# Node maximum by spread far values and one fused instruction, gathers written out, guard moved forward

## The chip, the cores and the metric

The kernel runs on one core of one Trainium2 chip. The number is the device time of one execution in microseconds (us). Before the change it was 7248.17 us (median of three runs, 7239.38 to 7265.98).

## The reference, cut to what matters

The reference is a chain of four graph attention (or convolution) layers and four feed-forward layers on 3125 nodes with 256 features. The edges of a layer are given as pairs of node numbers. What the change touches is how an edge layer is computed. The first layer has four heads and no maximum; the guard replaces a weight that is not a number by 0:

```python
h = x @ Wh
alpha_src, alpha_dst = h @ a1, h @ a2
s = alpha_src[src] + alpha_dst[dst]
e = jnp.exp(-jax.nn.leaky_relu(s, ALPHA))
e = jnp.where(jnp.isnan(e), 0.0, e)
rowsum = segment_sum(e, src)
hp = segment_sum(e[:, None] * h[dst], src)
...
```

The third layer (twice, one head) and the router of the fourth (four heads) use a softmax over the edges of a node, with its maximum:

```python
e = jax.nn.leaky_relu(el[src] + er[dst], NEG_SLOPE)
emax = jax.ops.segment_max(e, dst, num_segments=n)
ex = jnp.exp(e - emax[dst])
denom = jax.ops.segment_sum(ex, dst, num_segments=n)
alpha = ex / denom[dst]
out = jax.ops.segment_sum(hp[src] * alpha[:, None], dst, num_segments=n)
```

## The kernel before

The nodes lie in 25 tiles of 128. The edges are sorted into slots by the tile of their near node: a column holds up to 128 edges of one tile, and a group is two columns (`G = 2`). `edge_pass` runs over the groups. Each engine has its own program, a loop whose turn is ten groups (`U = 10`), with ten buffers of everything. Semaphores order the engines, and the order within an engine is written out by hand: `body(it, j)` calls the parts with an offset, so that `ahead(rate, it, j + 3)` does the rating of the group that is three ahead of the one being summed.

For group g the steps are these. POOL gathers the rows of the far nodes from a table in HBM, 128 rows an instruction, two a group (L702). It takes their numbers from the small tile `IDX`, which ACT copies out of `other` (L719), and it waits for that copy and for the sum of group g - 10, whose buffer it reuses. DVE makes the selection S, edges x nodes, by comparing each edge's node number with 0 to 127 (L992). PE transposes S (L836), ACT copies the transpose to ST (L725). PE multiplies ST with the near values (`rate`, L820), DVE adds the far values (L914), takes the leaky maximum (L919), ACT the exponential (`weigh`, L739 or L742). The gathered rows are scaled by the weights (ACT L748 or L756, DVE L901), PE sums them per node with S (`add_up`, L804), and DVE adds the sum to `acc` (L871, L881, or L886 and L889).

With `guard`, DVE takes the maximum of the weights with 0 (L897) just ahead of its scaling; ACT's scaling `scale_half` waits for it.

With a softmax, more is done per group. The far values are shifted to be positive (`shift_far`, L977) into FAR. The greatest far value of each node of the tile is needed:

- one head: ACT scales both columns of S by FAR (`values`, L767), PE transposes the two products into `psV` (L828), DVE reduces them by maximum (`find_best`, L936);
- four heads: ACT scales the first column of S four times (L767), DVE scales the second and takes the maximum of both in four instructions (`join`, L984), PE transposes four tiles, and DVE reduces 4 x 128.

From the maximum DVE makes the node's new base (L942, L947, L959), its drop (L965) and stores it (`keep_base`, L971); L953 copies the near values beside the base (`copy_near`), since `rate` gives both to PE at once (L820).

At the start of a turn DVE and PE load the numbers of the tiles of the turn's groups from memory into registers (`tile_ids`, L427). In the passes without a softmax both load 20, in those with one DVE loads 14 and PE none.

`program` calls `edge_pass` five times: without a softmax with four heads and the guard (260 values a row, 210 groups) and with two heads (258 values, 210 groups); with a softmax twice with one head (257 values, 220 groups) and once with four heads (20 values, 160 groups). `edge_filter` (L2200) gathers in the same way (L2247 with the index copy L2264, 256 values, 210 groups). Each call is a stage of its own, with a barrier of all engines ahead of it.

## Time and profile before

| | us |
|---|---|
| median of three runs | 7248.17 |
| profiled execution, whole | 7243.76 |
| its span | 7242.0 |
| PE busy | 5010.0 (69%) |
| DVE busy | 3953.7 (55%) |
| POOL busy | 3509.2 (48%) |
| ACT busy | 2703.9 (37%) |

The profile is of one execution. Busy time is the time in which an engine has an instruction running; two that overlap count once. A matmul on f32 data has two records, each with a weight load of its own (PEld); a transpose has one. The granted clock is the share of 2.4 GHz that TensorE was given: 1.00 is 2.4 GHz and 0.50 is 1.2 GHz, and a value between is a mix of the two over the stretch. The shares are averages over stages with different limits, so they say little about one pass.

### The profile page before, as it was taken

What the parts mean: (1) busy time and instruction counts of PE and PEld (TensorE: products, weight loads), DVE (VectorE), ACT (ScalarE), POOL (GpSimd) and SP (SyncE); (2) the same over time, 40 slices, a digit from 0 to 9 for tenths busy, and PEclk for the clock granted to TensorE, in tenths of its full rate; (3) what the DMA queues carried; (4) which work ended last, traced back from release to release, by engine and by line L of the source; (5) the groups of instructions that cost most, each with busy time, mean ns of one, the idle gap of its engine ahead of it and who ended that gap; (6) DMA issues with size and microseconds to landing.
All of it is one profiled execution on the core that took longest, in us unless ns stands there. A gap on an engine that the chain in (4) does not pass through costs nothing. (4 is left out here: it accounts for less than half of the span.)

```text
span 7242.0 us, 110774 instructions
## 1 busy us (share of the span) xinstructions
PE 5010.0 (69%) x21971; PEld 3849.4 (53%) x21972; DVE 3953.7 (55%) x15345; ACT 2703.9 (37%) x9118; POOL 3509.2 (48%) x3631
## 2 busy tenths in 40 slices
PE   0102777399788618983888688817689987888698
PEld 0001666266466516772666466616356654777576
DVE  6612666433366641114888688762357743998622
ACT  0001555322244402222777477701321142555321
POOL 3676766577277527604777376500057710554100
PEclk9955878699887759996888788859789995555599
DMA  4113334000133325542334333400044410000000
GB/s 186 36 39 50 96 91 88 15 10 10 44 104 103 78 80 168 178 152 81 98 96 94 71 98 96 83 9 12 14 110 130 131 26 6 6 5 5 17 12 18
DMA packets 399874, 497.10 MB, mean 69 GB/s; under 512 B 213760, under 2 KB 308155, under 8 KB 398620
## 3 DMA queue, kind: packets, MB, share of 16 engines
q0 software_dynamic: 150976, 312.71, 18.2%
q1 hardware_dynamic: 240156, 168.36, 8.1%
q10 hardware_dynamic: 8640, 14.97, 0.5%
q14 instruction: 75, 0.61, 0.0%
q8 instruction: 27, 0.44, 0.0%
HBM read 423.65 MB, written 72.12 MB: 68 GB/s over the span
## 5 line engine op out<-in xcount | busy, mean ns | idle before, releaser
L702 POOL DMA_INDIRECT e_ROWS<-table,e_IDX x2040 | 1985.9, 973 | 1118.6 <-ACT e_IDX L719 541.6
L804 PE MATMUL e_psO<-e_ROWS,e_S 128*128 128x257 f32 (+3 forms) x4080 | 1307.7, 450 | 102.3 <-ACT e_ROWS L756 50.7
L804 PEld LDWEIGHTS e_psO<-e_ROWS,e_S 128*128 128x128 f32 x4080 | 852.7, 242 | 194.2 <-DVE acc L871 70.3
L836 PE MATMUL e_psS<-ident,e_S 128*128 128x128 f32 x2040 | 507.0, 339 | 523.4 <-DVE e_S L992 352.0
L2247 POOL DMA_INDIRECT e_ROWS<-table,e_IDX x420 | 400.5, 954 | 631.0 <-ACT e_IDX L2264 526.2
L836 PEld LDWEIGHTS e_psS<-ident,e_S 128*128 128x128 f32 x2040 | 302.4, 172 | 667.6 <-DVE e_S L992 394.6
L725 ACT ACTIVATE e_ST<-e_psS 128x256 f32<-128x256 f32 x1020 | 386.1, 379 | 661.8 <-PE e_psS L836 659.5
L767 ACT ACTIVATE e_VAL<-e_S,e_FAR 128x128 f32<-128x128 f32 x1520 | 508.0, 392 | 297.7 <-DVE e_FAR L977 295.6
L820 PEld LDWEIGHTS e_psZ<-e_NB,e_ST 128*128 128x128 f32 x2400 | 417.4, 246 | 259.6 <-issue 184.4
L1513 PE MATMUL m_psA<-XT,m_W 128*128 x1440 | 408.1, 441 | 195.6 <-DMA m_W<-in_fw 132.7
L820 PE MATMUL e_psZ<-e_NB,e_ST 128*128 128x2 f32 (+1 forms) x2400 | 440.9, 290 | 132.0 <-DVE e_NB L959 65.7
L1576 DVE SCALAR_TENSOR_TENSOR X<-m_psB,gates,X 128x256 f32 x275 | 133.1, 484 | 680.9 <-PE m_psB L1537 666.5
L177 POOL DMA_INDIRECT src_table<-src_rec,src_row x391 | 381.9, 977 | 214.3 <-issue 118.1
L177 POOL DMA_INDIRECT dst_table<-dst_rec,dst_row x391 | 390.0, 998 | 180.5 <-issue 118.0
L828 PE MATMUL e_psV<-ident,e_VAL 128*128 128x128 f32 x1520 | 371.2, 360 | 142.1 <-ACT e_VAL L767 128.9
L871 DVE TENSOR_TENSOR acc<-e_psO,acc 128x260 f32 (+1 forms) x840 | 358.1, 426 | 185.0 <-PE e_psO L804 121.3
L756 ACT ACTIVATE e_ROWS<-e_ROWS 128x64 f32<-128x64 f32 (+1 forms) x1260 | 369.4, 356 | 207.8 <-DVE e_ROWS L897 206.7
L1513 PEld LDWEIGHTS m_psA<-XT,m_W 128*128 128x128 f32 x1440 | 272.8, 193 | 327.1 <-issue 222.0
L748 ACT ACTIVATE e_ROWS<-e_ROWS 128x256 f32<-128x256 f32 x880 | 394.3, 496 | 0.6
L828 PEld LDWEIGHTS e_psV<-ident,e_VAL 128*128 128x128 f32 x1520 | 245.3, 182 | 221.0 <-ACT e_VAL L767 150.8
L1553 ACT ACTIVATE m_H<-m_psA,m_B 128x640 f32<-128x640 f32 x180 | 142.7, 793 | 505.6 <-PE m_psA L1513 490.9
L936 DVE TENSOR_REDUCE e_best<-e_psV 128x1 f32<-128x256 f32 (+1 forms) x600 | 296.3, 494 | 38.6 <-PE e_psV L828 38.4
(425 smaller groups left out, 9831.3 us busy)
## 6 DMA issues: line engine op xcount, KB each, us to landing
m_W<-in_mW SPq DMA_DIRECT2D x64, 1024.0 KB, 5.6
e_ROWS<-table,e_IDX POOLq DMA_INDIRECT x2460
src_table<-os_fill ACTq DMA_DIRECT2D x20, 693.0 KB
e_FE<-src_table SPq DMA_DIRECT2D x210, 64.0 KB
src_rec<-in_attr SPq DMA_DIRECT2D x3, 3234.0 KB
rows<-pt_zeros SPq DMA_DIRECT2D x4, 2048.0 KB, 13.9
m_XR<-rows SPq DMA_DIRECT2D x32, 256.0 KB
results<-m_Y SPq DMA_DIRECT2D x32, 256.0 KB, 2.2
```

Of the source, the lines that this page charges most:

```text
L177: pool.indirect_dma_start(out=self.table, out_offset=bass.IndirectOffsetOnAxis(ap=self.row[0:here, c:c + 1], axis=0), in_=self.rec[0:here, ...
L702: pool.indirect_dma_start(out=ROWS[:, v, i, :], out_offset=None, in_=table, in_offset=bass.IndirectOffsetOnAxis(ap=IDX[:, v, i:i + 1], axi ...
L725: act.activation(ST[:, v, :, :], psS[:, v % 2, 0:G * P].rearrange("p (i n) -> p i n", n=P), ACT.Copy)\
L748: ins = act.activation(ROWS[:, v, i, 0:hd], ROWS[:, v, i, 0:hd], ACT.Copy, scale=ROWS[:, v, i, hd:tw])
L756: ins = act.activation(ROWS[:, v, 1, part], ROWS[:, v, 1, part], ACT.Copy, scale=ROWS[:, v, 1, h * f1 + hd:(h + 1) * f1])
L767: ins = act.activation(VAL[:, v, i, h, :], S[:, v, i, :], ACT.Copy, scale=FAR[:, v, i, h:h + 1])
L804: ins = pe.matmul(psO[:, v % 2, i % each, 0:tw], S[:, v, i, :], ROWS[:, v, i, :], start=(shared or i == 0), stop=(shared or i == G - 1))
L820: ins = pe.matmul(zeta(v)[:, i, :], ST[:, v, i, :], rhs, start=True, stop=True)
L828: ins = pe.transpose(psV[:, v % 2, n * P:(n + 1) * P], VAL[:, v, i, h, :], k.ident[:])
L836: ins = pe.transpose(psS[:, v % 2, i * P:(i + 1) * P], S[:, v, i, :], k.ident[:])
L1513: ins = pe.matmul(psA[:, n % 2, half, 0:HALF], w[:, i, c * P:(c + 1) * P], src(i, half), start=(i == 0), stop=(i == ks - 1))
L2247: pool.indirect_dma_start(out=ROWS[:, v, i, :], out_offset=None, in_=table, in_offset=bass.IndirectOffsetOnAxis(ap=IDX[:, v, i:i + 1], axi ...
```

## The change

It has four parts.

1. Gathers. `IDX` and ACT's copies go. POOL's loop is written out for all groups, and each gather takes its numbers straight from `other`. POOL now waits for `summed` alone, and in the first pass for the tables of slots.
2. Maximum per node. `values` and `join` go. PE spreads the far values: a matmul with FAR, broadcast to 128 columns, as weights and the identity as the moving operand puts each edge's far value into all 128 partitions of `psV`, 128 columns for each head and each of the two columns. DVE multiplies that with ST and takes the maximum over the 256 edges in one `tensor_tensor_reduce` a head, which also writes the products to `MASKED`. With four heads `psV` is used in two pieces of two heads each. `shift_far` is one group earlier with one head.
3. `copy_near` moves from DVE to ACT, which loads ten tile numbers a turn for it. `keep_base` is a tensor_tensor in place of a tensor_scalar.
4. Guard. The maximum with 0 becomes `keep_numbers`, first in DVE's body.

```diff
@@ edge_pass, POOL
-                pool.wait_ge(q["idx_made"], 1 + g + 1)
-                need(pool, q["summed"], it, j - (U - 1))
+            for g in range(n_loop * U):
+                v = g % U
+                if slots is not None and g in (0, U):
+                    pool.wait_ge(noted, 1 + (2 if g == 0 else 2 * len(pieces)))
+                if g >= U:
+                    pool.wait_ge(q["summed"], 1 + g - (U - 1))
                 pool.nop(nofuse=True)
                 for i in range(G):
+                    c = g * G + i
-                                            in_offset=bass.IndirectOffsetOnAxis(ap=IDX[:, v, i:i + 1], axis=0))\
+                                            in_offset=bass.IndirectOffsetOnAxis(ap=other[:, c:c + 1], axis=0))\
...
@@ edge_pass, ACT
-            def values(it, j):
-                act.wait_ge(q["far_made"], 1 + g + 1)
-                act.wait_ge(q["sel"], 1 + g + 1)
-                for i in range(G - 1 if joined else G):
-                    for h in range(na):
-                        ins = act.activation(VAL[:, v, i, h, :], S[:, v, i, :], ACT.Copy, scale=FAR[:, v, i, h:h + 1])
+            def copy_near(it, j, tile):
+                v = j % U
+                need(act, q["rated"], it, j - (U - 1))
+                act.activation(NB[:, v, 0, :], near[:, ds(tile, 1), :].squeeze(1), ACT.Copy).then_inc(q["near_made"], 1)
...
@@ edge_pass, PE
-            def turn_values(it, j):
-                pe.wait_ge(q["joined" if joined else "val"], 1 + g + 1)
-                need(pe, q["best_made"], it, j - 1)
-                for n, (i, h) in enumerate(turned):
-                    ins = pe.transpose(psV[:, v % 2, n * P:(n + 1) * P], VAL[:, v, i, h, :], k.ident[:])
+            def spread_far(it, j):
+                g, v = it * U + j, j % U
+                pe.wait_ge(q["far_made"], 1 + g + 1)
+                for n in range(pieces_v):
+                    need_piece(pe, it, j, n)
+                    for a in range(heads_v):
+                        h = n * heads_v + a
+                        for i in range(G):
+                            at = (a * G + i) * P
+                            ins = pe.matmul(psV[:, bank(v, n), at:at + P], FAR[:, v, i, h:h + 1].broadcast_to([P, P]),
+                                            k.ident[:], start=True, stop=True)
+                    ins.then_inc(q["val_t"], 1)
...
@@ edge_pass, DVE
-                w = ROWS[:, v, :, hd:tw:f1]
                 if guard:
-
-                    dve.tensor_scalar(w, w, 0.0, None, ALU.max).then_inc(q["guarded"], 1)
                     dve.wait_ge(q["guarded"], 1 + g + 1)
...
             def find_best(it, j):
                 g, v = it * U + j, j % U
-                dve.wait_ge(q["val_t"], 1 + g + 1)
-                flat = psV[:, v % 2, 0:len(turned) * P]
-                dve.tensor_reduce(best[:, v, :], flat.rearrange("p (a e) -> p a e", a=na), AX.X, ALU.max)\
-                   .then_inc(q["best_made"], 1)
+                dve.wait_ge(q["sel_out"], 1 + g + 1)
+                here = ST[:, v, :, :].rearrange("p i e -> p (i e)")
+                for n in range(pieces_v):
+                    dve.wait_ge(q["val_t"], 1 + g * pieces_v + n + 1)
+                    need_piece(dve, it, j, n)
+                    dve.nop(nofuse=True)
+                    for a in range(heads_v):
+                        h = n * heads_v + a
+                        ins = dve.tensor_tensor_reduce(MASKED[:, bank(v, n), a, :],
+                                                       psV[:, bank(v, n), a * (G * P):(a + 1) * (G * P)],
+                                                       here, 1.0, 0.0, ALU.mult, ALU.max, best[:, v, h:h + 1])
+                    ins.then_inc(q["best_made"], 1)
...
-                dve.tensor_scalar(col(base, tile), NB[:, v, 1, :], 0.0, None, ALU.add).then_inc(q["base_kept"], 1)
+                dve.tensor_tensor(col(base, tile), NB[:, v, 1, :], NB[:, v, 1, :], ALU.max).then_inc(q["base_kept"], 1)
...
-            def join(it, j):
-                for h in range(na):
-                    ins = dve.scalar_tensor_tensor(out=VAL[:, v, 1, h, :], in0=S[:, v, 1, :],
-                                                   scalar=FAR[:, v, 1, h:h + 1], in1=VAL[:, v, 0, h, :],
-                                                   op0=ALU.mult, op1=ALU.max)
...
                 if softmax is None:
+                    if guard:
+                        ahead(keep_numbers, it, j + 1)
                     ahead(add_near, it, j + 2)
```

`edge_filter` gets part 1 in the same form.

The next rows are DVE's order in the softmax pass with four heads, from the leaky maximum to the sum of the maximum and the near values. Before:

```order
L919 SCALAR_TENSOR_TENSOR e_z<-e_z 128x8
L982 REGISTER_ALU
L984 SCALAR_TENSOR_TENSOR e_VAL<-e_S,e_FAR,e_VAL 128x128 x4
L925 TENSOR_TENSOR e_z<-e_z,e_psZ 128x8
L936 TENSOR_REDUCE e_best<-e_psV 128x4
L953 ISA
L953 TENSOR_SCALAR e_NB<-near 128x4
L942 TENSOR_TENSOR e_sumt<-e_best,near 128x4
```

and after:

```order
L923 SCALAR_TENSOR_TENSOR e_z<-e_z 128x8
L929 TENSOR_TENSOR e_z<-e_z,e_psZ 128x8
L946 ISA e_MASKED,e_best<-e_psV,e_ST 128x256
L946 ISA e_best 128x1
L946 ISA e_MASKED,e_best<-e_psV,e_ST 128x256
L946 ISA e_best 128x1
L946 ISA e_MASKED,e_best<-e_psV,e_ST 128x256
L946 ISA e_best 128x1
L946 ISA e_MASKED,e_best<-e_psV,e_ST 128x256
L946 ISA e_best 128x1
L954 ISA
L954 TENSOR_TENSOR e_sumt<-e_best,near 128x4
```

The four joins (L984), the reduction and the copy are gone; in their place stand four fused instructions over 256 elements, each with a second instruction that writes the maximum of one head.

The following rows are PE's order in one body of the same pass (`e_psO` is the sum, `e_psS` the transposed selection, `e_psZ` the rating). Before:

```order
L804 MATMUL e_psO<-e_ROWS,e_S 128x20 x2
L828 MATMUL e_psV<-ident,e_VAL 128x128 x4
L833 REGISTER_ALU
L836 MATMUL e_psS<-ident,e_S 128x128 x2
L820 MATMUL e_psZ<-e_NB,e_ST 128x8 x2
```

and after:

```order
L800 MATMUL e_psO<-e_ROWS,e_S 128x20 x2
L690 REGISTER_ALU
L828 MATMUL e_psV<-ident,e_FAR 128x128 x4
L690 REGISTER_ALU
L828 MATMUL e_psV<-ident,e_FAR 128x128 x4
L834 REGISTER_ALU
L837 MATMUL e_psS<-ident,e_S 128x128 x2
L816 MATMUL e_psZ<-e_NB,e_ST 128x8 x2
```

Four transposes became two pieces of four matmuls; the place in the body is the same.

Last, DVE's order in one body of the first pass. Before:

```order
L914 TENSOR_TENSOR e_z<-e_psZ,e_ROWS 128x8
L992 ISA
L992 TENSOR_TENSOR e_S<-iota,src_local 128x256
L919 SCALAR_TENSOR_TENSOR e_z<-e_z 128x8
L897 TENSOR_SCALAR e_ROWS<-e_ROWS 128x8
L901 TENSOR_TENSOR e_ROWS<-e_ROWS 128x4x64
```

and after:

```order
L907 TENSOR_SCALAR e_ROWS<-e_ROWS 128x8
L918 TENSOR_TENSOR e_z<-e_psZ,e_ROWS 128x8
L990 ISA
L990 TENSOR_TENSOR e_S<-iota,src_local 128x256
L923 SCALAR_TENSOR_TENSOR e_z<-e_z 128x8
L899 TENSOR_TENSOR e_ROWS<-e_ROWS 128x4x64
```

The guard moved from the fifth place to the first.

## Rows read from the trace of the kernel before

**Rows 1.** Windows, one per gathering pass: us, each engine's busy time, granted clock, DMA.

```profile
684.00:1269.00 585.00, 440.98 (x2074) 363.54 (x2074) 391.97 (x1454) 325.21 (x1449) 387.72 (x400) 0.80 0.37 91
1963.00:2498.00 535.00, 429.70 (x2067) 341.30 (x2067) 344.46 (x1240) 250.60 (x1028) 400.09 (x412) 0.81 0.42 102
3413.00:4004.00 591.00, 497.89 (x2594) 396.18 (x2594) 484.47 (x2809) 451.79 (x1724) 407.07 (x425) 0.88 0.42 95
...
5293.00:5821.00 528.00, 497.52 (x2076) 329.23 (x2076) 366.10 (x826) 98.23 (x414) 399.90 (x420) 0.98 0.51 129
6173.00:6789.00 616.00, 510.85 (x2180) 448.99 (x2178) 558.92 (x2960) 325.69 (x1228) 294.70 (x300) 0.50 0.07 5
```

**Rows 2.** Timeline of POOL: start, duration, engine, line, [idle before]; scatter, gather.

```profile
241.13 0.96 POOL L177 DMA_INDIRECT src_table<-src_rec,src_row  x1 [0.30 <-issue]
...
2207.08 0.95 POOL L702 DMA_INDIRECT e_ROWS<-table,e_IDX  x1 [0.30 <-issue]
```

**Rows 3.** Timeline of DVE in the first softmax pass with one head.

```profile
3622.42 0.42 DVE L936 TENSOR_REDUCE e_best<-e_psV 128x1 f32<-128x256 f32 x1
...
3622.88 0.16 DVE L942 TENSOR_TENSOR e_sumt<-e_best,near 128x1 f32<-128x1 f32 x1
...
3624.73 0.42 DVE L936 TENSOR_REDUCE e_best<-e_psV 128x1 f32<-128x256 f32 x1
```

**Rows 4.** Timeline of DVE in the softmax pass with four heads.

```profile
6423.12 1.14 DVE L984 SCALAR_TENSOR_TENSOR e_VAL<-e_S,e_FAR,e_VAL 128x128 f32<-128x128 f32 x4
...
6424.18 0.15 DVE L925 TENSOR_TENSOR e_z<-e_z,e_psZ 128x8 f32<-128x8 f32 x1
6424.25 0.69 DVE L936 TENSOR_REDUCE e_best<-e_psV 128x4 f32<-128x512 f32 x1
...
6424.97 0.16 DVE L942 TENSOR_TENSOR e_sumt<-e_best,near 128x4 f32<-128x4 f32 x1
...
6426.79 1.14 DVE L984 SCALAR_TENSOR_TENSOR e_VAL<-e_S,e_FAR,e_VAL 128x128 f32<-128x128 f32 x4
```

**Rows 5.** Windows (granted clock behind POOL's busy time), and one stream of PE.

```profile
3526.00:3528.00 2.00, 2.00 (x7) 1.52 (x7) 1.47 (x10) 1.67 (x8) 1.23 (x2) 0.50 0.42 95
3528.00:3530.00 2.00, 2.00 (x16) 1.81 (x15) 1.53 (x7) 1.35 (x7) 1.61 (x2) 0.98 0.35 103
...
1360.00:1361.00 1.00, 1.00 (x8) 1.00 (x8) 1.00 (x4) 0.45 (x2) 0.89 (x1) 0.70 0.03 1
...
1376.63 4.54 PE L1303 MATMUL k_psH<-k_XS,k_W 128*128 128x128 f32 x20
```

**Rows 6.** DVE timeline, first pass; the high clock, then the low.

```profile
920.62 0.15 DVE L914 TENSOR_TENSOR e_z<-e_psZ,e_ROWS 128x8 f32<-128x8 f32 x1
...
921.10 0.17 DVE L897 TENSOR_SCALAR e_ROWS<-e_ROWS 128x8 f32<-128x8 f32 x1
...
922.01 1.00 DVE L871 TENSOR_TENSOR acc<-e_psO,acc 128x260 f32 x2 [0.28 <-PE e_psO L804]
...
689.18 0.47 DVE L901 TENSOR_TENSOR e_ROWS<-e_ROWS 128x256 f32<-128x256 f32 x1
...
692.19 0.47 DVE L901 TENSOR_TENSOR e_ROWS<-e_ROWS 128x256 f32<-128x256 f32 x1
```

**Rows 7.** Timeline of POOL and DVE in the pass with four heads.

```profile
6425.67 0.94 POOL L702 DMA_INDIRECT e_ROWS<-table,e_IDX  x1 [1.38 <-ACT e_IDX L719]
...
6426.27 0.33 DVE L971 TENSOR_SCALAR base<-e_NB 128x4 f32 x1
```

**Rows 8.** Timeline of DVE with an accumulator, in the stage that ranks tokens.

```profile
4903.81 0.48 DVE L2051 TENSOR_SCALAR_CACHE_REDUCE p_cmp<-p_row,p_sc 128x256 f32<-128x256 f32 x1
4904.21 0.09 DVE L2051 DVE_READ_ACCUMULATOR p_cmp<-p_row,p_sc 128x1 f32 x1
4904.21 0.35 DVE L2053 SCALAR_TENSOR_TENSOR p_cmp<-p_row,p_sc,p_low 128x128 f32<-128x128 f32 x1
```

**Rows 9.** Groups of instructions: busy us, mean ns of one, idle before; the scan.

```profile
L317 DVE TENSOR_TENSOR_SCAN or_rank<-or_ones_m,or_start,or_hit 128x256 f32<-128x256 f32 x25 | 19.5, 779 | 3.0
```

104 lines of the change are left out of this document (38 added, 66 removed).

## The prediction

> **What bounds the kernel now.** I read the stretches of the gathering passes first, each from its first to its last accumulation [rows 1]. The change touches six of them. In the order of the program they are the first attention pass (585 us, 210 groups of two columns), the second (535 us, 210 groups), the two softmax passes with one head (591 us, 220 groups; the second of them, 594 us, reads the same), the edge filter (528 us, 210 groups) and the softmax pass with four heads (616 us, 160 groups). All six together are 3,449 of 7,242 us; nothing outside them is edited.
>
> Then the timeline of POOL alone [rows 2]. One gather takes 0.95 us and the next starts 0.30 us behind it: 1.25 us a gather, 2.50 us a group, 25.0 us for one turn of the loop (10 groups). The scatters of an earlier stage, which are already written out without a loop, keep the same 0.30 us. So 1.25 us is a floor that writing the gathers out will not lower. Against it stand 27.9 us a turn in the first pass (585/21), 25.5 in the second (535/21), 26.9 in the one-head softmax passes (591/22), 25.1 in the edge filter (528/21) and 38.5 in the four-head pass (616/16). The second pass and the filter are at the floor; the other four are paced by something else.
>
> The timeline of DVE says by what. In a one-head softmax pass one body takes 2.31 us from one reduction (L936) to the next, and DVE starts something all the time [rows 3]: it is full. ACT is nearly full as well, but it waits for DVE, not DVE for it. In the four-head pass a body takes 3.67 us from one group of joins (L984) to the next, again without a gap on DVE [rows 4]. A turn is longer than ten bodies, since at its end DVE and PE load their tile numbers into registers. PE then runs dry, and the windows of 2 us show what follows: the granted clock falls to 0.50, PE is busy through 3522 to 3528 at 1.2 GHz, and then the clock is 1.00 (2.4 GHz) again [rows 5]. While it is low, PE is the bound. In the first pass bodies at the low clock take 3.01 us [rows 6], which is what PE has to do: 20 passes over 128x128 f32 weights took 4.54 us at the low clock [rows 5], 0.215 us a pass with the last one's tail of about 0.25 taken off. A group of the first pass has four such pairs of weight load and 4-column pass (0.86), two transposes (0.43) and four passes of 260 columns (0.43 each by columns, 1.73), in sum 3.02.
>
> **The change part by part.** *Gathers written out, the index copy gone.* This removes one 0.19 us ACT instruction a group and one wait of POOL. In passes at the floor that buys nothing but the start: I take -5 us for the second pass, the filter and the starts of all passes together (bounds 0 and -12, which is 535 less 526, and 528 less 525). The four-head pass waits 1.38 us a group for the index [rows 7], but its body of 3.67 is far above 2.50, so this wait is the consumer's own pace seen from POOL; its removal is worth nothing.
>
> *Guard forward, first pass.* Now DVE does the maximum with zero 0.48 us into its body (L897 at 921.10, the body began at 920.62). ACT starts its four scalings only behind it, PE starts the sums only behind those, and DVE then waits 0.28 us for PE at L871 [rows 6]. With the guard first in the body ACT starts some 0.45 us earlier and the wait goes. What is late next is POOL's floor. The second pass has the same structure without a guard and takes 25.5 us a turn against 27.9. Bodies at the low clock stay 3.01, since PE bounds them. The gain is at most 585 - 526 = 59 us and at least 0; I take 42, most of the way to the second pass (50 us away), as ACT scales four pieces of a row here and two there.
>
> *Maximum per node, one head (two passes, 22 turns each).* ACT loses two scalings of S (0.69 us) and gains a small copy of `near` (0.19). DVE loses the copy L953, but that ran in the shadow of the reduction: L942 starts 0.04 us behind the reduction's end (3622.42 + 0.42, then 3622.88) and would not start earlier without it. So the old cost is the 0.46 us from L936 to L942 [rows 3]. The new instruction is not in this trace. The nearest rows are the fused comparisons with an accumulator of another stage: 256 elements take 0.48 us, the read of the accumulator starts 0.40 us in and takes 0.09, and the next instruction starts with that read [rows 8]. So 0.40 us each in a row, and 0.40 + 0.09 + 0.04 = 0.53 until the dependent sum may start. That is +0.07 us a body; with the added waits I take +0.08, or +0.8 us a turn. Bounds: -0.06 (the accumulator read free, as cheap as 0.40) and +0.35 (as slow per element as the scan, 0.78 us for 256 [rows 9]).
>
> PE in these passes gives two transposes (one pass each) for two f32 matmuls (two passes each, hi and lo, as all f32 matmuls here have two records). At the high clock PE has slack: 0.107 us a pass more, twice, on 1.7 of 2.3 us. At the low clock a group costs PE 3.44 now (four passes of 257 columns 1.72, the four over ST 0.86, four transposes 0.86) and 3.87 then. About two groups a turn fall there, so +0.86 us. Together 1.66 us a turn, 44 turns: +73 us. Bounds: -30 (the instruction at 0.40 and PE's extra hidden) and +190.
>
> ACT now loads ten tile numbers a turn too. DVE loads fourteen at the same moment, in about 2 us, so ACT's are covered; uncovered they would cost up to 2 us a turn, 60 turns, 120 us. That is kept for the upper end.
>
> *Maximum per node, four heads (160 groups).* DVE loses the four joins: from L984 to L925 1.06 us, of which 0.08 comes back, as L925 must now wait 0.19 us behind L919 instead of 0.11: 0.98. It loses the reduction, 0.72 us from L936 to L942 [rows 4]. It gains four fused instructions: three at 0.40 and one at 0.53, 1.73 us. Net +0.03 a body, +0.08 with the second pair's waits: +13 us over 160. Bounds: -0.26 a body (1.44, at the reduction's 0.36 us for each 256 elements) and +1.3 (scan speed). So DVE does as much work as before: it is 1,024 elements a group both ways.
>
> PE is what grows. It has 14 passes a group now (four transposes of values, two of S, four and four of the 20- and 8-column matmuls) and 26 then, the eight new matmuls being 16. At the low clock, at which this whole pass runs (0.50 in [rows 1]), that is 26 x 0.215 = 5.58 us against a body of 3.7; at the high clock 2.8, under DVE's 3.75. Which it will be is the main question. The low clock now goes with passes of 8 and 20 columns and transposes. A stream of 128-column f32 matmuls took the clock from 0.50 at 1358 to 0.70 in 1360 to 1361 [rows 5], and a softmax pass with one head, where PE is full at the low clock, climbs back each turn. The new PE stream, 16 of 26 passes of that kind and no gap, should climb too, and fall at each turn's end. I take 6.5 us at the low clock a turn, as in the one-head pass (3521.6 to 3528): 6.5 x (1 - 3.75/5.58) = 2.1 us, 15 times, +32 us. Together +45 us.
>
> **Two rules weighed.** DVE's L971 takes 0.33 us in the four-head pass, where the small instructions around it take 0.15, and ends at 6426.60, with the gather that began at 6425.67 [rows 7]. The Trainium skill (SBUF — State Buffer, Who interferes with whom) says that DVE's tensor_scalar can need a port pair that GpSimd holds, and tensor_tensor does not need its write side. The trace agrees. By it the change to tensor_tensor would spare up to 0.33 - 0.15 = 0.18 us in each of the 160 bodies, 29 us, and my sum would be +42; but DVE's next instruction (L901) starts 0.08 us behind L971 all the same, so no body gets shorter and my sum has 0. The skill (VectorE: DVE Perf Modes, Rules for kernel authors) also calls tensor_reduce on a hot path the slowest DVE op, one to restructure. Here 256 elements of it from PSUM take 0.42 us, no more than other instructions of that size; by the rule the sum would drop below zero, by the row it does not.
>
> **The sum.** -42 - 5 + 73 + 45 = +71 us. The profiled execution took 7243.76 us (span 7242.0 and 1.8 around it), 4 us under the median of 7248.17, so I predict 7315 us.
>
> **The rivals.** (1) The high clock never comes in the four-head pass. Then its body is PE's 5.58 us: (5.58 - 3.67) x 160 = +306 instead of +45, 7576 us. For it: 616 us at 0.50 now. Against it: the climbs in [rows 5]. (2) It gets faster, by one mechanism: the denser matmul stream brings the clock back earlier at each of the 60 turn ends, and the fused instruction costs no more than the old reduction. The low stretch costs a one-head pass up to 1.3 us a turn now (26.9 less ten bodies of 2.31 and a stall of some 2.5 us). With half of it gone the one-head passes give -28 us, the four-head pass -0, and the total is -42 - 5 - 28 = -75: 7169 us. It decides if the fused instruction is at or under 0.46 us up to its dependent. (3) The parts cancel: fused instruction at 0.46, +0.43 x 1 group a turn on PE (+19), the four-head pass +15, the guard -42, the rest -5: 7231 us, no change. (4) The fused instruction runs at scan speed: +0.32 x 10 x 44 = +140 and +1.3 x 160 = +208 on top of -47 and the PE terms of +70: 7615 us.
>
> **How the numbers follow.** The measurement of this kernel tells about 0.5% (36 us) from no change. Forecast (7284 to 7420) 0.46, rival 1 0.09, rival 4 0.05, rival 2 0.19, rival 3 0.21. From these: faster 0.20, same 0.24, slower 0.56. The range reaches down to rival 2's 7169 and up, past the forecast's own range by ACT's uncovered loads, to 7480; rivals 1 and 4 lie outside it.
>
> **What the profile after would show.** Right: the first pass near 543 us; fused instruction 0.48 us with a read of 0.09; one-head bodies of 2.4 us and passes of 625 to 635 us; the four-head pass with a granted clock of 0.8 or more, and about 660 us. Wrong: a four-head pass at 0.50 (rival 1), a body under 2.3 us in the one-head pass (rival 2), fused instructions of 0.7 us or more (rival 4), or POOL gathers closer than 1.25 us, which would open the second pass and the filter too.

## The result, and the profile after

The changed kernel runs in **7398.49 us** (median of 4 runs, 7390.78 to 7412.49), the kernel before in 7243.77 us in the same runs. The ratio is 1.0207, 95% interval 1.0185 to 1.0228: about 150 us or 2.1% slower. I had predicted 7315 us, 71 above the profiled execution of before. The sign was right and the time lies in the range, but the loss is twice the one forecast, so at least one term of the sum was badly off.

The profiled execution took 7395.62 us (span 7393.8), 151.8 us more span than before. The windows by pass, which answer to [rows 1] (columns as there):

```profile
684.00:1246.00 562.00, 462.16 (x2074) 367.57 (x2072) 368.75 (x1453) 311.11 (x1245) 383.37 (x398) 0.78 0.38 95
1930.00:2472.00 542.00, 439.83 (x2077) 349.82 (x2075) 346.99 (x1249) 243.71 (x829) 402.14 (x413) 0.79 0.41 101
3385.00:4022.00 637.00, 507.69 (x3015) 438.10 (x3013) 497.50 (x2804) 343.15 (x1295) 403.50 (x422) 0.94 0.39 88
4128.00:4766.00 638.00, 515.89 (x3021) 446.31 (x3020) 498.55 (x2807) 343.45 (x1297) 405.96 (x423) 0.93 0.38 88
5362.00:5891.00 529.00, 497.30 (x2078) 329.64 (x2079) 367.82 (x829) 79.38 (x210) 400.33 (x420) 0.98 0.51 129
6244.00:6941.00 697.00, 532.88 (x4036) 506.72 (x4035) 538.48 (x3274) 120.01 (x621) 283.40 (x298) 0.91 0.06 5
```

The second pass and the edge filter have not moved. The four-head pass now runs at a granted clock of 0.91, mostly 2.4 GHz, where it was at 0.50, and is longer all the same. The best ruler for a pass is the tile that DVE writes once a group. Its rows give count, min/median/max in ns, and the start of the first and the last; of before, one head and then four heads:

```profile
L992 DVE TENSOR_TENSOR e_S<-iota,dst_local x220: 411/426/499, 3393.4 to 3993.8; 128x256 f32<-128x256 f32 x110
...
L992 DVE TENSOR_TENSOR e_S<-iota,r_local x160: 408/426/450, 6147.0 to 6774.0; 128x256 f32<-128x256 f32 x160
```

and of after:

```profile
L990 DVE TENSOR_TENSOR e_S<-iota,dst_local x220: 417/424/472, 3362.5 to 4011.3; 128x256 f32<-128x256 f32 x110
...
L990 DVE TENSOR_TENSOR e_S<-iota,r_local x160: 417/425/427, 6216.8 to 6924.7; 128x256 f32<-128x256 f32 x160
```

The first softmax pass starts 31 us earlier, lasts 48.4 us longer (648.8 for 600.4), and the one behind it 48.3 longer (648.1 for 599.8). The four-head pass lasts 80.9 us longer (707.9 for 627.0). With the edges of the passes: -31 ahead of the softmax passes, +50 and +50 for one head, 0 for the filter, +82 for four heads, in sum +151.

Inside a one-head body (2.60 us, 2.31 before [rows 3]) DVE's timeline of after reads (start, duration):

```profile
3563.63 0.16 DVE L929 TENSOR_TENSOR e_z<-e_z,e_psZ 128x2 f32<-128x2 f32 x1
3563.84 0.42 DVE L946 CUSTOM_DVE_ANT_0 e_MASKED<-e_psV,e_ST 128x256 f32<-128x256 f32 x1
3564.19 0.08 DVE L946 DVE_READ_ACCUMULATOR2_ANT e_best<- 128x1 f32 x1
3564.41 0.16 DVE L954 TENSOR_TENSOR e_sumt<-e_best,near 128x1 f32<-128x1 f32 x1
3564.58 0.43 DVE L990 TENSOR_TENSOR e_S<-iota,dst_local 128x256 f32<-128x256 f32 x1
```

The fused instruction is cheap: 0.42 us, its read 0.35 behind its start. But it begins 0.21 us behind L929, where the old reduction began 0.10 behind the same addition; the dependent sum comes 0.57 behind it (0.46 before), and the selection 0.17 behind the sum (0.12 before). All the growth is in what stands between instructions.

In the four-head pass a body is 3.83 us (3.67 before). The larger part of its 81 us lies at the ends of turns. DVE's timeline there ([idle before <- releaser]):

```profile
6421.47 0.19 DVE L899 TENSOR_TENSOR e_ROWS<-e_ROWS 128x32 f32<-128x32 f32 x1 [4.87 <-issue]
```

The body with the turn's end takes 8.5 to 9.1 or 10.4 to 10.9 us, by turns; before, 5.5 or 7.4. DVE's waits between 6260 and 6700 us (us in total, times, longest), before and then after:

```profile
DVE e_ROWS L901 <- issue: 27.7, 11, 3.4
```

```profile
DVE e_ROWS L899 <- issue: 54.1, 10, 6.4
```

"Issue" is time in which nothing that the profile shows holds the engine. So every turn has a stall of 5.4 us where it had 2.5, and no semaphore explains it. What does differ is one DMA queue, which loads instructions. Its packets, MB and share in the four-head pass, before and then after:

```profile
q14 instruction: 6, 0.05, 0.0%
```

```profile
q14 instruction: 80, 0.66, 0.3%
```

### The profile page after: what moved, and what is told of

It reads as the page before. It is cut to its first block and busy times, and to the rows that moved or that the text cites. A ratio compares the mean times of both kernels' runs of the same rounds, so it can differ in the third digit from the quotient of the medians.

```text
span 7393.8 us, 112114 instructions
## 1 busy us (share of the span) xinstructions
PE 5091.2 (69%) x24771; PEld 4016.8 (54%) x24772; DVE 3938.9 (53%) x15665; ACT 2225.6 (30%) x6969; POOL 3494.5 (47%) x3631
## 5 line engine op out<-in xcount | busy, mean ns | idle before, releaser
L800 PE MATMUL e_psO<-e_ROWS,e_S 128*128 128x257 f32 (+3 forms) x4080 | 1227.5, 428 | 123.5 <-DVE e_ROWS L899 82.5
L715 POOL DMA_INDIRECT e_ROWS<-table,dst_other x880 | 843.5, 959 | 447.2 <-issue 224.8
L715 POOL DMA_INDIRECT e_ROWS<-table,src_other x840 | 826.0, 983 | 431.0 <-issue 220.7
L800 PEld LDWEIGHTS e_psO<-e_ROWS,e_S 128*128 128x128 f32 x4080 | 775.8, 219 | 209.8 <-issue 116.4
L828 PE MATMUL e_psV<-ident,e_FAR 128*128 128x128 f32 x4320 | 652.0, 296 | 94.0 <-DVE e_best L946 83.0
L2244 POOL DMA_INDIRECT e_ROWS<-table,src_other x420 | 400.3, 953 | 632.3 <-POOLq L80 504.5
L828 PEld LDWEIGHTS e_psV<-ident,e_FAR 128*128 128x128 f32 x4320 | 617.8, 207 | 139.6 <-DVE e_best L946 92.1
L816 PE MATMUL e_psZ<-e_NB,e_ST 128*128 128x2 f32 (+1 forms) x2400 | 359.0, 255 | 228.6 <-issue 112.4
L816 PEld LDWEIGHTS e_psZ<-e_NB,e_ST 128*128 128x128 f32 x2400 | 337.7, 203 | 319.5 <-issue 285.1
L715 POOL DMA_INDIRECT e_ROWS<-table,r_other x320 | 304.4, 951 | 393.4 <-PE e_psO L800 328.1
L946 DVE CUSTOM_DVE_ANT_0 e_MASKED<-e_psV,e_ST 128x256 f32<-128x256 f32 x1080 | 421.8, 423 | 77.3 <-PE e_psV L828 25.9
```

What stands on the lines that cost most here:

```text
L715: pool.indirect_dma_start(out=ROWS[:, v, i, :], out_offset=None, in_=table, in_offset=bass.IndirectOffsetOnAxis(ap=other[:, c:c + 1], axis ...
L800: ins = pe.matmul(psO[:, v % 2, i % each, 0:tw], S[:, v, i, :], ROWS[:, v, i, :], start=(shared or i == 0), stop=(shared or i == G - 1))
L816: ins = pe.matmul(zeta(v)[:, i, :], ST[:, v, i, :], rhs, start=True, stop=True)
L828: ins = pe.matmul(psV[:, bank(v, n), at:at + P], FAR[:, v, i, h:h + 1].broadcast_to([P, P]), k.ident[:], start=True, stop=True)
L946: ins = dve.tensor_tensor_reduce(MASKED[:, bank(v, n), a, :], psV[:, bank(v, n), a * (G * P):(a + 1) * (G * P)], here, 1.0, 0.0, ALU.mult, ...
L2244: pool.indirect_dma_start(out=ROWS[:, v, i, :], out_offset=None, in_=table, in_offset=bass.IndirectOffsetOnAxis(ap=other[:, c:c + 1], axis ...
```

## The experiments

Each edit was run against the kernel before on the same chip. "Changed" is the kernel after the change, "body" the distance on DVE from one selection to the next. Theory A is that waits ahead of the fused instruction cost the body, B that the turn ends are loads of instructions, C that the removed copy had been free.

**gathers** and **gathers_guard**: the change without the new maximum. The first is the gather part of the diff alone (the index copy gone from ACT, the gathers of POOL written out); the second adds the guard's new place:

```diff
+                    if guard:
+                        ahead(keep_numbers, it, j + 1)
                     ahead(add_near, it, j + 2)
```

> The kernel before with the gathers written out and the index copies on ACT gone; maximum and guard as before. The changed kernel stands 22 us earlier at the end of its first pass and 10 us more at the start of its second, 32 in all before any softmax pass. Theory A: the guard's place gives the 22 and the gathers at most the 10; then this runs in 7234 us (7228 to 7240), and its first pass lasts as long as before, 606 us from first to last gather. Rival: the index copies and their round over ACT held the first pass back, and this alone gives the whole 32: 7212 us, first pass 585 us.

> The kernel before with gathers written out and the NaN guard forward; only the maximum per node is the old one. All theories expect the sum of what the changed kernel gained ahead of its first softmax pass, 32 us: 7212 us, and 186 us below the changed kernel, the whole of which would then be the new maximum. If the guard is what shortened the first pass, it is 22 us below the kernel with the gathers alone; by the rival (the index copies did it) it is at the same time as that one. If it comes out below 7200, the index copies cost the softmax passes too, and the new maximum costs more than the 186.

Measured: 7238.56 us, ratio 0.9996 (0.9986 to 1.0006), and 7199.85 us, ratio 0.9950 (0.9934 to 0.9966). The gathers alone are worth nothing that can be told, the guard 39 us between the medians and 33 by the ratios. The rival (index copies held the first pass back) falls: by selections the first pass lasts 614.3 us with the gathers alone and 585.8 with the guard. Part of these 28.5 us is scatter: in the four traces without the guard's new place (before, gathers, pads, before_moved) the pass lasts 605 to 614 us, in the ten with it 585 to 592, on average 22 less. Another 9 us lie between the first and the second pass (692.8 us with the gathers alone, 683.7 with the guard), where the granted clock ahead of the second pass differs (0.66 and 0.83 in the windows of 60 us). They are no sure gain: of the ten kernels with the guard's new place six have 684 us there and four (mixed, gg_copy_act, new_order, after_moved) 693, and the seven times of gathers_guard itself fall into four at 7195 to 7200 and three at 7215 to 7219. The new maximum costs all the rest: 199 us between the medians, 186 by the ratios.

**lean_waits**: the changed kernel without one wait of DVE's.

```diff
                     dve.wait_ge(q["val_t"], 1 + g * pieces_v + n + 1)
-                    need_piece(dve, it, j, n)
                     dve.nop(nofuse=True)
```

> The changed kernel without DVE's wait for the bank of the value it writes (the wait for best_made ahead of the fused instruction, which the sum of the group before has already made): 10 instructions fewer in a one-head loop of 231, 20 fewer in the four-head loop of 361. Theory A (sequencer work ahead of the fused instruction costs 0.11 us a body): each wait is about 0.04 us, so one-head bodies fall from 2.60 to 2.56, 18 us over 440 bodies, and four-head bodies by up to 0.08, 12 us; 7368 us with the four-head turn boundaries as they were. Theory B (boundary cost of 3 us a turn comes from DVE's loop having grown past what stays loaded): 341 instructions are still too many, the queue that loads instructions still carries some 78 packets in that pass, boundaries of 8.5 us and more stay; if they fell away it would show a threshold between the two sizes and give 48 us more, 7320. Rival: the waits lie beside the end of the instruction before and cost nothing: 7398.

Measured: 7369.33 us, ratio 1.0173 (1.0152 to 1.0194). That is theory A's sum, but its interval overlaps that of the changed kernel (1.0185 to 1.0228), and the parts are others. The one-head body fell from 2.60 to 2.53: the fused instruction starts 0.07 us earlier behind the addition ahead of it. So this wait, met long ago, cost 0.07 us. With four heads two such waits a body went and the body fell from 3.83 to 3.74. But the two one-head passes together did not get shorter (651.4 and 645.8): the granted clock was 0.88 and 0.90 in them for 0.94 and 0.92, with bodies at the low clock behind both stalls of a pair of turns, where the changed kernel has them behind the longer one alone. The gain showed in the four-head pass (694.0, -14) and by 14 us in a stretch between passes that the edit doesn't touch. So the wait's price is shown by the body and not by the total, whose agreement with theory A is chance.

**mixed**: the changed kernel with another edit in each softmax pass. In the first, DVE takes a plain maximum of the spread values; in the second, the copy of `near` is back on DVE; in the four-head pass a plain maximum serves two heads at once. In the first and last the mask is left out.

```diff
+                    if tag == "e40":
+                        ins = dve.tensor_reduce(best[:, v, :], psV[:, bank(v, n), 0:G * P], AX.X, ALU.max)
...
+                if tag == "e41":
+                    ahead(dve_copy_near, it, j + 4, tile4)
```

> The changed kernel with another edit in each softmax pass. First one-head pass: a plain maximum over the spread values in place of the fused instruction, with all its waits and the nop (the mask is left out). Theory A (half of the 0.29 a body is sequencer work, half the accumulator read's way to the next instruction): the body falls from 2.60 to 2.48. Rival 1 (the fused instruction and its read are the whole cost): 2.31 as before. Rival 2 (TensorE's products or ACT set the body): stays at 2.60. Second one-head pass: the copy of the near score back on DVE behind the fused instruction, none on ACT, no tile loads there. Theory A: it fills the wait behind the accumulator read, the body stays at 2.60 (2.58 to 2.68), pass 637 us within 8; rival (ACT's tile loads hold up each turn's start by 1.3 to 2.5 us): the pass is 25 to 50 us shorter. Four-head pass: a plain maximum for two heads at a time, so 2 instructions for 4 and their reads, 301 instructions in the loop (mask left out). Theory B (instruction loads): the queue of instruction loads falls from 78 packets to near the 5 of before, and the boundary bodies from 8.5 and more to 5.5 to 7.4; rival (the boundary is held by ACT's tile loads or by TensorE at its low clock): they stay at 8.5 and more, with 78 packets or not.

Measured: one run, 7303.45 us. In the first pass the body is 2.55: the fused instruction with its read costs 0.05 over a plain maximum. Both my number (2.48) and rivals 1 and 2 miss. Telling is that the sum starts 0.56 us behind the plain maximum too: this delay is not the accumulator's. The second pass shows whose it is:

```profile
4301.22 0.16 DVE L929 TENSOR_TENSOR e_z<-e_z,e_psZ 128x2 f32<-128x2 f32 x1
4301.44 0.42 DVE L952 CUSTOM_DVE_ANT_0 e_MASKED<-e_psV,e_ST 128x256 f32<-128x256 f32 x1
4301.79 0.08 DVE L952 DVE_READ_ACCUMULATOR2_ANT e_best<- 128x1 f32 x1
4301.79 0.15 DVE L971 TENSOR_SCALAR e_NB<-near 128x1 f32 x1
4301.91 0.16 DVE L960 TENSOR_TENSOR e_sumt<-e_best,near 128x1 f32<-128x1 f32 x1
4302.04 0.43 DVE L1001 TENSOR_TENSOR e_S<-iota,dst_local 128x256 f32<-128x256 f32 x1
```

With one instruction more on DVE the body is 2.47, 0.13 shorter, where theory A had expected 2.60: the sum starts 0.47 behind the fused instruction and the selection 0.13 behind the sum. The copy and the loads of tile numbers are also gone from ACT in this pass, but the sum waits only for DVE's own maximum, so its start does not hang on ACT. This gave theory C. In the four-head pass, with 301 instructions in the loop for 361, the queue of instruction loads carried 8 packets, and the bodies at turn ends took 5.7 and 7.6 us: theory B as expected.

**copy_back** and **best_new**: theory C in every softmax pass, then with semaphores once a group.

```diff
                 ahead(find_best, it, j + 4)
+                ahead(copy_near, it, j + 4, tile4)
                 ahead(best_sum, it, j + 4, tile4)
```

That is DVE's body; the copy is gone from ACT's, and with it ACT's loads of tile numbers. best_new has beside it, in DVE's `find_best` and in PE's `spread_far`:

```diff
+                dve.wait_ge(q["val_t"], 1 + g + 1)
+                dve.nop(nofuse=True)
                 for n in range(pieces_v):
-                    dve.wait_ge(q["val_t"], 1 + g * pieces_v + n + 1)
-                    need_piece(dve, it, j, n)
-                    dve.nop(nofuse=True)
...
+                need(pe, q["best_made"], it, j - 2 + pieces_v)
                 for n in range(pieces_v):
-                    need_piece(pe, it, j, n)
```

> The changed kernel with the copy of the near score back on DVE behind the fused instruction in every softmax pass, and so none of it on ACT. Theory C (the copy filled the wait between the maximum and the sum that reads it, so its 0.12 us were free and taking it off DVE cost 0.10 instead of saving it): one-head bodies of 2.47 to 2.50 instead of 2.60, four-head bodies 3.73 instead of 3.83, both one-head passes about 15 us shorter, the four-head pass 10 to 16; its loop grows to 371 instructions, so the boundaries of 8.5 us and more and the 80 packets stay. In all 7355 us (7340 to 7370). Rival (my step on record: one instruction fewer on DVE is 0.12 a body less): the return of the copy costs 0.12 x 600 bodies, 7470 us. Rival 2 (what helped in the second one-head pass of the mixed kernel was only ACT's loads of tile numbers gone): pass times fall, bodies stay 2.60.

> The changed kernel with the copy of the near score back on DVE, and semaphores counted once a group in place of once a bank (val_t and best_made), without DVE's wait for its own bank: a four-head loop on DVE of 311 instructions where the changed one has 361. Theory B (loop length): as with the plain maximum at 301 instructions, the packets of the instruction queue in that pass fall from 80 to about 8 and boundary bodies from 8.5 to 10.6 to 5.6 to 7.6; pass 7 falls by some 45 us by this and by 16 by the copy, to 645 us. One-head bodies 2.40; their passes 630 us as TensorE's low clock gives half back. In all 7295 us (7275 to 7315). If 311 instructions and the 40 reads of the accumulators behind them are still too many, the packets stay at 80 and it ends at 7340. Rival (the boundary is ACT's tile loads, which are also gone here): boundaries fall but the packets stay.

Measured: 7345.40 us, ratio 1.0142 (1.0121 to 1.0163), bodies 2.47 and 3.69: theory C holds, and one more instruction on DVE (and one less on ACT) made the kernel 50 us faster. Then 7332.20 us, ratio 1.0119 (1.0100 to 1.0139): the most frequent one-head body is the expected 2.40 (many others are 2.50), but 78 packets in the four-head pass and turn ends of 8.1 and 10.1 us. 311 instructions were still too many, as the last sentence of the expectation allowed, though the ACT loads were gone; so ACT's loads of tile numbers are not the stall. The pass was even longer (710.4 us, 692.3 in copy_back): bodies are 3.77, and behind every turn's end one or two take 5.2 to 5.5. I put that down to the banks, which are now handed over by group; no run shows it alone.

**gg_copy_act**: the reverse, on gathers_guard with its old maximum; only the copy moves to ACT.

```diff
-                ahead(copy_near, it, j + 4, tile4)
                 ahead(best_sum, it, j + 4, tile4)
...
+                if softmax is not None:
+                    ahead(copy_near, it, j + 4, tile4)
```

> Gathers written out, guard forward, old maximum (7199.9 us), and as its only other edit the copy of the near score moved from DVE to ACT, as the changed kernel has it. Theory C (the copy stands in the wait between the maximum and its sum): DVE's one-head body stays at 2.29 to 2.33, from the maximum's start to the sum's 0.56 where it was 0.46, and the selection behind it 0.16 where it was 0.12; ACT, busy for 75% of the pass, carries 0.2 more a body and the loads of tile numbers at each turn, so the kernel runs in 7200 to 7230 us. Rival (my step on record, DVE saves the whole 0.12 of the copy): one-head bodies of 2.19 and 7140 to 7160 us.

Measured: 7316.96 us, ratio 1.0104 (1.0087 to 1.0121), 117 us over gathers_guard, 42 of them in the two one-head passes and 69 in the four-head pass. Neither number was met. The timeline has the sum 0.56 behind the reduction:

```profile
3575.31 0.42 DVE L936 TENSOR_REDUCE e_best<-e_psV 128x1 f32<-128x256 f32 x1
3575.87 0.16 DVE L942 TENSOR_TENSOR e_sumt<-e_best,near 128x1 f32<-128x1 f32 x1
3576.01 0.42 DVE L987 TENSOR_TENSOR e_S<-iota,dst_local 128x256 f32<-128x256 f32 x1
```

The intervals are those expected, but I had not added them up: the body is 2.44, +0.13, and 3.77 with four heads. And the four-head pass had a surprise: 79 packets of instruction loads and turn ends of 9.1 and 11.0 us, with a loop of only 271 instructions on DVE. Length alone could not be what decides.

**pads**: instructions that do nothing in DVE's loops of the kernel before.

```diff
+                    for _ in range({"e2": 20, "e40": 8, "e41": 18, "e7": 12}.get(tag, 0)):
+                        dve.wait_ge(q["sel"], 1)
+                        dve.nop(nofuse=True)
                     body(it, j, tiles[j], tiles4[j])
```

> The kernel before with instructions that do nothing (waits that are met already) added to DVE's loops, nothing else changed: second pass 130 made 330, first one-head pass 220 made 300, second one-head pass 220 made 400, four-head pass 281 made 401. Theory B (a loop too long for what stays loaded is fetched again each turn): packets of the instruction queue rise from 4 to 9 a pass to some 5 a turn in the loops of 400 and 401, and turn boundaries there grow by 3 us, while the loop of 300 keeps its 4 to 9 packets; the loop of 330 tells on which side of the limit that is. Rival (the boundary of the changed four-head pass came from the new maximum itself): packets and boundaries stay as they were, only the bodies grow by the pads, 0.03 to 0.05 us each.

Measured: one run, 8006.89 us. The loop of 300 has 1 packet in 500 us and turn ends of 4.8 and 6.7 us (4.4 and 6.2 before). The loops of 330, 400 and 401 have 68 in 500, 73 in 600 and 77 in 800 us, about 5 a turn. Their turn ends are 7.6 to 8.2 us (before 4.3), 8.0 and 9.9 (4.3 and 6.2), and 9 and 11 (5.5 and 7.4). The stall came without the new maximum, so theory B holds against its rival. But with gg_copy_act beside it, a loop of 300 stays and one of 271 doesn't. The pads also price an idle instruction, a met wait with its nop: eight a body made it 2.81 us for 2.32 and eighteen 3.50, 0.06 us each.

**after_moved** and **before_moved**. A packet of this queue is 0.66 MB / 80 = 8.2 KB. I counted where DVE's loop of the four-head pass begins in its program in each kernel so far, and asked in which blocks of instructions it lies. Then two runs moved a loop and changed nothing in it, with 32 idle instructions ahead of it in the changed kernel and 100 in the kernel before:

```diff
+            for _ in range(32 if tag == "e7" else 0):
+                dve.wait_ge(q["sel"], 1)
+                dve.nop(nofuse=True)
             with dve.Fori(0, n_loop - 1) as it:
```

> The changed kernel with 32 instructions that do nothing (waits that are met) put ahead of the four-head loop on DVE, outside it, so that the loop of 361 instructions begins 32 places later in the program; nothing in it changes. Length alone did not decide so far: a loop of 271 was fetched again each turn, one of 301 was not. Theory B2 (instructions are loaded in blocks of 128, and a loop stays if it touches at most three of them; one common offset of 67 to 71 places puts all nine four-head loops run so far on the right side): the packets of the instruction queue in that pass fall from 80 to 8 to 10, the boundary bodies from 9.1 and 10.6 to 6.2 and 8.0, and the kernel from 7398 to 7355 us (7345 to 7365). Theory B (length alone) and the rival (the new maximum's own work at the boundary): nothing falls, 7399 us and 80 packets.

> The kernel before with 100 such instructions ahead of its four-head loop on DVE (281 instructions, 6 packets and boundary bodies of 5.5 and 7.4 in that pass), outside it; nothing else changes. Theory B2: by the same count the loop now touches four blocks of 128 instructions, is fetched again each turn, with about 5 packets a turn, 78 to 80 in the pass, boundary bodies of 8.6 and 10.3, and the kernel runs in 7290 us (7275 to 7300), of which 4 us are the 100 instructions themselves. Theory B (length alone) and the rival: 7248 us at most, 6 packets.

Measured, on a chip on which the kernel before took 7261.38 us: after_moved 7370.53 us, ratio 1.0157 (1.0131 to 1.0182) where the changed kernel has 1.0207; before_moved 7308.60 us, ratio 1.0070 (1.0046 to 1.0095). The queue's rows in the four-head pass (packets, MB, share), and DVE's waits from 6260 to 6700 us, of after_moved:

```profile
q14 instruction: 10, 0.08, 0.0%
```

```profile
DVE e_ROWS L899 <- issue: 27.0, 10, 3.7
```

and of before_moved:

```profile
q14 instruction: 77, 0.63, 0.3%
```

```profile
DVE e_ROWS L901 <- issue: 52.4, 10, 6.2
```

Both went as theory B2 says and its rivals do not: the packets fell from 80 to 10 in the one and rose from 6 to 77 in the other, turn ends fell to 6.0 and 7.8 and rose to 8.3 and 10.2. The four-head pass of the changed kernel lasts 671.3 us for 707.9, that of the kernel before 675.4 for 627.0, some 6 us of it the 100 idle instructions. The times themselves lie above both expected ranges (7345 to 7365 and 7275 to 7300), as the kernel before does on this chip, 18 us above its time elsewhere; by the ratios they would be some 7357 and 7294 there.

| four-head loop on DVE | begins at | instructions | packets in the pass |
|---|---|---|---|
| before | 3527 | 281 | 6 |
| before_moved | 3627 | 281 | 77 |
| gathers_guard, gg_order | 3547 | 281 | 8 |
| gg_copy_act | 3503 | 271 | 79 |
| mixed | 3596 | 301 | 8 |
| best_new, new_order | 3621 | 311 | 78, 77 |
| lean_waits | 3581 | 341 | 80 |
| changed | 3620 | 361 | 80 |
| after_moved | 3652 | 361 | 10 |

The places are counted in the program, and the chip may hold some more ahead of them. With one unknown offset for all, blocks of 128 instructions and at most three touched by the loop put every row here, with copy_back (371 at 3664) and pads (401 at 3987), on its right side; blocks of 64, 256 or 512 do so for no number of blocks and no offset. Sizes from 124 to 132 fit as well, so 128 is the only power of two that does, not the only size. The Trainium skill (Runtime: NRT & Kernel Launch, Instruction fetch mechanics) states that instructions come in blocks of 256 into a store of 512 and that a taken branch whose target has left the window forces a fetch; the stall at the branch agrees with the trace (the 4.87 us of issue stand between the last instruction of a turn and the first of the next), while the block size differs: two blocks of 256 fit no offset, so the measurement decides.

**gg_order** and **new_order**: theory C turned into an order in which DVE's two chains alternate.

```diff
+                ahead(find_best, it, j + 4)
+                ahead(copy_near, it, j + 4, tile4)
                 ahead(add_near, it, j + 2)
+                ahead(best_sum, it, j + 4, tile4)
                 ahead(shift_far, it, j + lead)
                 ahead(leaky, it, j + 2)
+                ahead(best_leaky, it, j + 4)
                 ahead(minus_base, it, j + 2)
+                ahead(new_base, it, j + 4, tile4)
                 ahead(select, it, j + lead + 1)
+                ahead(base_drop, it, j + 4, tile4)
                 ahead(keep_sum, it, j, tile)
                 ahead(keep_base, it, j + 4, tile4)
```

> The kernel before with gathers written out, the guard forward and the old maximum (7199.9 us), and DVE's body in the softmax passes in another order: the chain from the maximum to the base and the chain of the edge scores alternate, with the long selection and sum between, so that no instruction follows directly on the one that it waits for. Theory C (waits for DVE's own results are a good part of the body: 0.19 or 0.20 us from start to start where an instruction follows the one it needs, 0.07 where it doesn't): one-head bodies fall from 2.31 to 2.1 if DVE alone sets them, four-head bodies from 3.67 to 3.4; then 60 to 130 us less, 7070 to 7140. Rival (TensorE is as full as DVE: 84% busy in the pass): bodies settle at TensorE's 2.2 and 3.6 and it ends at 7160 to 7185. Rival 2: the base comes later in the body and TensorE waits for it: no gain or up to 40 us slower, 7200 to 7240.

> The kernel with new maximum, copy back on DVE and semaphores once a group (7332 us), and the same alternating order of DVE's body that brought the old maximum from 7200 to 7098. Theory C: one-head bodies fall from 2.40 to some 2.05 to 2.2 (TensorE's own 2.2 a body is then what holds them: 16 products a body against 12 with the old maximum), four-head bodies from 3.77 to 3.45, their boundaries of 8 to 10 stay with the 311 instructions of the loop. In all 7200 to 7260 us. Rival (the new maximum costs only through DVE's waits in its order): it comes down to the 7098 of the old maximum in this order or below it. Rival 2 (TensorE is already the bound): no gain, 7310 or more.

Measured: gg_order 7098.25 us, ratio 0.9804 (0.9784 to 0.9825), the fastest of all, 102 us under gathers_guard by nothing but the order (35, 28 and 38 us in the three softmax passes). new_order 7228.39 us, ratio 0.9981 (0.9972 to 0.9991). Part of a body of gg_order in a one-head pass:

```profile
3590.41 0.41 DVE L923 TENSOR_REDUCE e_best<-e_psV 128x1 f32<-128x256 f32 x1
3590.74 0.14 DVE L940 TENSOR_SCALAR e_NB<-near 128x1 f32 x1
3590.81 0.15 DVE L901 TENSOR_TENSOR e_z<-e_psZ,e_FAR 128x2 f32<-128x2 f32 x1
3590.87 0.15 DVE L929 TENSOR_TENSOR e_sumt<-e_best,near 128x1 f32<-128x1 f32 x1
3591.26 0.16 DVE L964 TENSOR_TENSOR e_FAR<-e_ROWS,shift 128x2 f32<-128x2 f32 x1 [0.24 <-DMA e_ROWS<-table,dst_other]
3591.33 0.15 DVE L906 SCALAR_TENSOR_TENSOR e_z<-e_z 128x2 f32<-128x2 f32 x1
```

Instructions of 0.15 us now start 0.06 to 0.08 apart, and the most frequent body takes 1.97. What is late next is in the bracket: DVE waits for the gathered rows, since POOL's 2.50 us a group [rows 2] is now the slower. A turn takes 25.7 us, near POOL's 25.0. The rival with TensorE at 2.2 a body falls. By selections the first one-head pass lasts 565.6 us with the old maximum and 565.0 with the new (most frequent body 2.01). So in this order the new maximum costs the pass nothing; but as the gathers pace both kernels here, that doesn't say that it costs DVE nothing. Of the 130 us between the two kernels 120 are in the four-head pass, 703.9 us for 583.4: the loads of instructions at each turn's end (77 packets in the table), and bodies of 3.77 against 3.39. How much of the 3.77 is the new maximum's and how much the handing over of banks by group was not tried.

## Why the prediction was right or wrong

The sum was +71 and the span grew by 152. Of the 81 us that it lacks, 37 are loads of instructions, for which it had no term, 28 are the one-head passes, and 16 are missing from the gains ahead of them (-31 for -47).

- **Gathers, -5.** Right in size, and not to be told from nothing (0.9996). POOL's 0.95 + 0.30 did not change.
- **Guard, -42.** The 39 us between the medians are near, but by luck: the pass itself got 22 us shorter, not 42 (traces with the guard's new place against those without; 22 in the changed kernel against before as well). Bodies at the high clock fell as expected, those at the low clock stayed at 3.01, and a third of the turns keep four or five of them, another third three. The rest is scatter of the pass and 9 us ahead of the second pass that come and go.
- **One head, +73.** Measured +101. The step that failed is "L942 ... would not start earlier without it": true, but without the copy it starts *later*, 0.56 us behind the maximum for 0.46, and the selection behind it 0.14 to 0.17 later for 0.12. I had put the removed copy at nothing, between two bounds that were both about the new instruction. The term of +0.08 a body measured +0.29: 0.13 the copy gone (mixed, copy_back, and the reverse in gg_copy_act), 0.07 one redundant wait (lean_waits), and what is left, 0.09 (best_new, 2.40, against 2.31), the other waits, the nop and the fused instruction, whose own share is at most the 0.05 of mixed. The price of the fused instruction itself was forecast too high (0.40 in a row, measured 0.35).
- **TensorE at the low clock, +0.86 a turn.** Wrong in sign. The granted clock rose from 0.88 to 0.94: behind the shorter of the two stalls no body is at the low clock any more, and the bodies lose 1.0 us in two turns where they lost 2.3. That gave back some 0.7 us a turn, as rival 2 had it, and was outweighed by bodies 0.29 longer. That the denser matmuls are the cause is only in part shown. For it: gg_copy_act, with bodies of 2.44 and the old transposes, stayed at 0.87 and 0.88. Against it as the whole cause: lean_waits, with the same matmuls in shorter bodies, had 0.88 and 0.90, and in copy_back two passes of the same code had 0.88 and 0.93 and lasted 635.5 and 623.8 us.
- **Four heads, +45.** Measured +82. The main question was answered rightly, the clock comes back after each turn's end:

```profile
6424.00:6426.00 2.00, 2.00 (x11) 2.00 (x10) 1.76 (x12) 0.00 (x0) 1.49 (x2) 0.50 0.06 9
6426.00:6428.00 2.00, 2.00 (x14) 2.00 (x12) 1.66 (x10) 0.47 (x3) 0.00 (x0) 0.57 0.08 5
6428.00:6430.00 2.00, 2.00 (x20) 2.00 (x20) 1.75 (x14) 0.20 (x3) 0.76 (x1) 1.00 0.00 0
```

  Bodies of 3.83 for a forecast of 3.75 are near. What the sum lacked altogether is the turn end: 37 us in this pass (707.9 less 671.3) are loads of instructions, shown by moving the loop. No rival of mine had it. Without them the pass is 44 us longer than before, which looks like my +45, but the parts differ: longer bodies cost 23 us where I had 13, and turn ends and low clock together 21 where I had 32.
- **ACT's loads of tile numbers, covered.** Held up: copy_back without them differs from the changed kernel by what the bodies explain, and best_new keeps the stall.
- **The weighed rules.** DVE's write of `base` fell from 0.33 [rows 7] to 0.16 us, as the rule of the Trainium skill on the shared port (SBUF — State Buffer, Who interferes with whom) would have it. But in gathers and gathers_guard, where it is still a tensor_scalar, it takes 0.17 in the median too. So writing the gathers out was enough, and no run shows that the other instruction does anything. "The trace agrees" in my prediction rested on one row; in the one-head passes of before the same tensor_scalar takes 0.15 us beside a gather and without one. Nor was it quite nothing for this pass to write the gathers out: in gathers the body is 3.64 for 3.67 and the pass 5 us shorter. The restructured reduction brought nothing by itself: with its read it costs 0.05 us more than a plain maximum (mixed).

What stays open: why an instruction between the maximum and its sum lets the sum start 0.1 us earlier than it does with nothing between; the runs show that it does, with the reduction and with the fused instruction, not how.

## What to carry to other kernels

On an engine that is full of small instructions, read start-to-start distances, not durations: a small instruction behind a long one on whose result the next depends can cost less than nothing, and taking it away buys no time. Order dependent chains so that they alternate; here that alone was worth 102 us. And look at a loop's size and at the place where it begins. By the rule that fits these runs, a loop of 257 instructions or fewer can't touch more than three blocks of 128, one of more than 384 always does, and between them the place decides: 32 idle instructions ahead of the loop took 37 us off a pass here.

## What I had not expected of the hardware

A loop on DVE that touches a fourth block of 128 instructions pays about 3 us at each turn (5.4 against 2.5 us of "issue"), with 5 packets of 8.2 KB on the instruction queue. A wait that is already met costs 0.07 us in front of a fused instruction with one head and 0.09 for two with four heads; an idle instruction costs 0.06. The fused multiply and maximum over 256 f32 from PSUM and SBUF starts every 0.35 us, as fast as a plain maximum. And shorter bodies do not always shorten a pass: in lean_waits the granted clock was lower and the one-head passes no shorter. As the two passes of copy_back differ by 12 us with the same code, a single pass shows no less than that.
